# Smaller pieces of the first weight loads, and another order of VectorE's work in the mixture stage

## What was changed

The three loads at the start of the program are cut into pieces of 2 row blocks instead of 4, so that there are 24 transfers instead of 12. In the mixture stage the scaling of chunk c and the alpha chain of chunk c+1 are issued to VectorE ahead of the residual adds of chunk c-1, where they stood behind them, and the scaling stands ahead of the alpha chain. All operations stay the same.

```diff
@@ -436,9 +436,9 @@
-        wsb, twS = load_w("wsb", ws, D, MD)
-        wkb, twK = load_w("wkb", wk, D, QD)
-        wvb, twV = load_w("wvb", wv, D, VD)
+        wsb, twS = load_w("wsb", ws, D, MD, per_dma=2)
+        wkb, twK = load_w("wkb", wk, D, QD, per_dma=2)
+        wvb, twV = load_w("wvb", wv, D, VD, per_dma=2)
@@ -1468,15 +1468,15 @@
             for c in range(NHC):
-                if c >= 1:
-                    x3a = ffn_x3_adds(c - 1)
-                if c + 1 < NHC:
-                    av_tok[c + 1] = ffn_alpha(c + 1)
                 alsc = alscb[c % 2]
                 vw = vop(lambda v, c=c, alsc=alsc: v.tensor_tensor(
                     vxwb.ap(0, 128, 0, KR), vxsb.ap(0, 128, c * KR, KR),
                     alsc.ap3(0, 128, KE, [[1, KE], [0, R]]), ALU.mult),
                     waits=[av_tok[c], vxwb_free] + vxwb.birth)
+                if c + 1 < NHC:
+                    av_tok[c + 1] = ffn_alpha(c + 1)
+                if c >= 1:
+                    x3a = ffn_x3_adds(c - 1)
                 for k0 in range(0, KRC, 4):
```

## What the kernel has to compute

```python
q = to_heads(hidden_states @ Wq, DK)
k = to_heads(hidden_states @ Wk, DK)
v = to_heads(hidden_states @ Wv, DV)
s = jnp.clip(to_heads(hidden_states @ Ws, M), CLAMP_MIN, CLAMP_MAX)
...
h = jax.nn.relu(jnp.einsum('bsd,de->bse', x, W1) + b1)
alpha = jax.nn.softmax(jnp.einsum('bse,ek->bsk', h, W2) + b2, axis=-1)
vx = jnp.einsum('krd,bsd->bskr', V, x)
uvx = jnp.einsum('kdr,bskr->bskd', U, vx)
out = jnp.einsum('bsk,bskd->bsd', alpha, uvx)
...
x = _layernorm(x + ffn(x))
```

## The kernel as it stood

| what | value |
|---|---|
| time, median of 2 runs | 1939.02 us (1932.54 to 1945.51) |
| time of the profiled execution | 1930.2 us |
| its span, slowest core (3) | 1928.5 us |
| spans of the eight cores | 1919.4 to 1928.5 us |
| TensorE busy | 1311.0 us, 68% |
| VectorE busy | 532.4 us, 28% |
| ScalarE busy | 409.1 us, 21% |
| mean granted TensorE clock | 0.771 of full speed |
| TensorE waiting for wsb, wkb, wvb in the first 135 us | 24.2, 17.1 and 33.4 us |

### One profiled run, no edit

The page is one execution under the profiler, slowest core; times in us unless marked ns, Lnnn a source line. Parts: engine busy times, 40 slices in busy tenths (PEclk is TensorE's granted clock), DMA queues, the critical chain, the costliest instruction groups (busy, mean ns, idle before and its releaser), DMA issues.

```text
span 1928.5 us, 18686 instructions; the slowest of 8 cores (1919.4 to 1928.5 us)
## 1 busy us (share of the span) xinstructions
PE 1311.0 (68%) x6800; PEld 645.8 (33%) x6800; DVE 532.4 (28%) x886; ACT 409.1 (21%) x552; POOL 221.3 (11%) x208
## 2 busy tenths in 40 slices
PE   2449898978995545688585648968555477859552
PEld 0114444434443333333242213424333333324220
DVE  2013323242002222344331262000222234351134
ACT  0000000000114444321110122102444432020013
POOL 2000000000002111341100001100111144110000
PEclk7669998989995555689787868989555578879676
DMA  9950100003405000466965329971400055992502
GB/s 171 174 97 22 37 30 23 22 27 81 67 1 88 1 1 1 69 107 132 218 109 88 48 47 234 168 114 20 68 1 1 1 88 88 197 176 44 87 1 87
DMA packets 61322, 146.24 MB, mean 76 GB/s; under 512 B 7344, under 2 KB 11824, under 8 KB 55856
## 3 DMA queue, kind: packets, MB, share of 16 engines
q0 software_dynamic: 54608, 102.90, 34.9%
q1 hardware_dynamic: 5472, 33.76, 5.3%
q10 hardware_dynamic: 1152, 8.39, 1.1%
HBM read 237.45 MB, written 8.39 MB: 127 GB/s over the span
## 4 chain that ended last, share of the span: by engine, by line
PE 50%; DVE 15%; DMA 12%; ACT 9%; issue 6%; POOL 4%; another core or an unknown queue 3%; DVEq 1%; ACTq 0%; POOLq 0%
PE fb L245 48%; DMA wob<-wo 4%; DMA w1b<-w 3%; DMA wvb<-wv 3%; PE tb L245 3%; DMA wkb<-wk 2%; POOL wbf L265 2%; ACT rbuf L265 1%; DVE x1bufs L265 1%; DVE msq L265 1%; DVE xmf L265 1%; ACT wrw L265 1%; ACT cfm L265 1%; DVE sm L265 1%
## 5 line engine op out<-in xcount | busy, mean ns | idle before, releaser
L245 PE MATMUL fb<-w1b,x2fm 128*128 128x512 bf16 x512 | 129.1, 414 | 33.6 <-DMA w1b<-w 33.6
L245 PE MATMUL fb<-wvb,xpf 128*128 128x512 bf16 x512 | 119.7, 396 | 33.4 <-DMA wvb<-wv 33.4
L245 PE MATMUL fb<-wob,ofm 128*128 128x512 bf16 x512 | 121.9, 403 | 18.6 <-DMA wob<-wo 18.6
L245 PE MATMUL fb<-wgb,xmf 128*128 128x512 bf16 x512 | 129.1, 418 | 2.8 <-DVE psf L265 2.8
L245 PE MATMUL fb<-wvb,xmf 128*128 128x512 bf16 x512 | 116.2, 390 | 15.7 <-DMA wvb<-wv 15.7
L265 DVE TENSOR_TENSOR okb<-fb,rbuf 128x256 f32<-128x256 f32 x32 | 13.6, 424 | 307.8 <-ACT rbuf L265 168.8
L245 PE MATMUL fb<-wsb,xpf 128*128 128x512 bf16 x256 | 72.1, 449 | 36.4 <-DMA wsb<-ws 24.2
L245 PEld LDWEIGHTS fb<-w1b,x2fm 128*128 128x128 bf16 x512 | 51.9, 104 | 103.8 <-issue 55.1
L245 PEld LDWEIGHTS fb<-wvb,xpf 128*128 128x128 bf16 x512 | 51.2, 101 | 99.2 <-issue 44.7
L265 DVE TENSOR_TENSOR s1f<-s1f,fb 64x256 f32<-64x256 f32 (+1 forms) x48 | 24.1, 502 | 209.2 <-PE fb L245 207.5
L245 PEld LDWEIGHTS fb<-wob,ofm 128*128 128x128 bf16 x512 | 52.3, 103 | 87.3 <-issue 39.0
(11 more groups left out here) (149 smaller groups left out, 1895.0 us busy)
## 6 DMA issues: line engine op xcount, KB each, us to landing
strip<-x_main SPq DMA_DIRECT2D x24, 1024.0 KB, 10.2
wgb<-wg POOLq DMA_DIRECT2D x16, 1024.0 KB, 20.1
wob<-wo POOLq DMA_DIRECT2D x16, 1024.0 KB, 22.1
w1b<-w POOLq DMA_DIRECT2D x16, 1024.0 KB, 24.0
wsb<-ws POOLq DMA_DIRECT2D x8, 1024.0 KB, 24.5
strip<-x_pre SPq DMA_DIRECT2D x8, 1024.0 KB, 7.7
wkb<-wk POOLq DMA_DIRECT2D x8, 1024.0 KB, 40.4
wvb<-wv POOLq DMA_DIRECT2D x4, 2048.0 KB, 72.0
```

The lines of the kernel that those rows point to most:

```text
L245: t.matmul(o, l, r, start=a, stop=b, is_transpose=(True if tpp else None)))
```

## Timing with the edit

The kernel now needs 1.3% less time.

| what | before | after |
|---|---|---|
| time, median | 1933.39 us (10 runs) | 1909.49 us (11 runs) |
| ratio of the times | | 0.9872, 95% interval 0.9854 to 0.9889 |
| span of the profiled execution, slowest core | 1928.5 us (core 3) | 1909.3 us (core 0) |
| mixture stage, from the first alpha operation to the start of the operation behind the last statistics, mean of 8 cores and 2 halves | 58.9 us | 49.8 us |
| last piece of wvb awaited until, mean of 8 cores | 126.6 us | 124.1 us |

The changed kernel is 1.3% faster by the ratio, 24.7 us of 1933.4. Slow runs, in which one die lags behind the other, are left out of the ratio.

A forecast was written before the change was run, and what follows sets the result against it. The prediction took TensorE's wait for weights to bound the start and the chain through VectorE to bound the mixture stage. It summed 1939 - 22 (mixture) - 1 (start) = 1916 us, range 1902 to 1933.

The forecast's parts named there:

- the term of the mixture: Mixture stage: scaling and alpha ahead of the adds shorten the chain through VectorE, saving 11 us per half, 22 in both.
- that of the start: Loads at the start: smaller pieces leave 4 instead of 8 matmuls behind the last byte, saving about 1 us.
- the times from product to product: Mixture stage: steps to the second, third and fourth product of 8.6, 10.5 and 9.0 us, saving 4.3, 2.5 and 2.2.
- The last byte comes when it came: Loads at the start: halving the pieces moves no byte, so the last piece of wvb still lands at about 128 us.
- The strongest way to a slower kernel: Start: smaller pieces leave DMA engines short of queued work; a third more, 43 us, would give about 1960 us.
- The passing on of the first half's gain: After the first half's mixture stage: its 11 us are passed on if the next stage's weights have landed.

## Looking back

### Why the prediction was right

The forecast was 1916 us, 23 us less than 1939; measured were 1909.5 us, 24.7 us or 1.3% less than the kernel before (ratio 0.9872). Of the 6.5 us between the two times 5.6 lie in the start of the sum: 1939 was the median of two runs of the kernel before, ten gave 1933.4. Direction and mechanism were right. That the difference came within 2 us is in part luck: the term of the mixture was too high, that of the start too low, and some 3 us of the gain are in neither.

**The main cause is that VectorE now scales the next chunk's values, and computes the alpha after them, before it adds the previous product to the residual.** The forecast said that transposes and copy would so run beside the product and the adds. They do: the mixture stage shrank from 58.9 to 49.8 us per half, 18 us in both, and with the new order alone, on the old loads, the kernel ran at 0.989 of the time before (0.9816 to 0.9963), 21 us less. The scaling ahead of the adds alone gave 0.9898, the alpha chain ahead alone 0.9954. The first takes scaling, transposes and copy off the path. The second takes the 2.1 us of the alpha chain out from between adds and product and frees ScalarE: with the scaling alone ahead, ScalarE's copy to vxwf, for which the product waits, stands behind an exponential that waits for the adds, and the product started 2.1 us after the adds instead of 0.15.

**The mis-sized term: 11 us per half were forecast, 9.1 came, and 8.0 on the two profiled cores, which the following compares.** The forecast set the times from product to product at 8.6, 10.5 and 9.0 us. They were 9.6, 10.8 and 9.65 us (the first from the traced start less one matmul of 0.43 us that the trace lacks), 1.9 us more. The last product, which the forecast left out, took 6.6 us instead of 5.2 and cost 1.3 us more. The first product came 1.7 us sooner instead of 2.1, because its copy waits on ScalarE for the next exponential. In the other direction, the forecast read the old steps as 13 and 11.2 us where they were 13.30 and 11.45, and so counted 0.6 us too little.

Most of this comes from one assumption: the product was to stay as long as before, 5.5 to 5.8 us. It took 6.5 us, because the granted clock during it was 0.54, nearly all at the 1.2 GHz level, where it had been 0.63 to 0.69. With seven useless matmuls ahead of each product but the first, the clock in the products of the profiled core was 1.00, the 2.4 GHz level, the product took 3.6 us, and the stage 47.7 us in the mean: 11.2 us less than before, what had been forecast, though by products shorter than the forecast's. The Trainium skill, "TensorE: Matmul & The Clock Gate", section "HAM oscillation — how this bites in real kernels", describes bursts of matmuls between waits that each start at the lower clock. The trace agrees: in the old order and in the new the product starts with a matmul each 0.43 us, behind 3.16 us of idling in the new one, and with 1.3 to 1.9 us of idling ahead of it it took 3.6 us. But idling alone does not order the three: in the old order it was 4.2 to 6.2 us, then four transposes and 0.9 us more, and the product was granted more clock than in the new one. Why was not tested. Nor is the low clock certain in the new order: with it alone one core's products took 5.3 and 3.6 us in one half and 6.4 and 6.5 us in the other.

**The other mis-sized term: 1 us was forecast for the start, 3 to 4 came.** "The last byte comes when it came" was the step that failed. On one chip the kernel with the small pieces waited for the last piece of wvb until 120.6 us, three kernels with the large ones until 123.0 to 123.8 us, 2.8 us later in the mean; the 4 matmuls fewer behind it gave 0.7 us more, where about 1 was forecast. A part of the earlier landing is the rate: 182 GB/s in the first 48 us against 179 (means of 8 cores) are 0.16 MB, 0.9 us. What brings the rest stays open; the order of the transfers changed with their size, since four to eight small pieces were on their way at a time instead of up to eight large ones, and no run parts the two. The gain holds up to the first mixture stage, which began 3.4 us earlier. Over the whole kernel this part alone measured 0.9981 (0.9952 to 1.0011), which can't be told from nothing.

**The strongest way to a slower kernel did not happen.** It was that smaller pieces, each waiting for one before it, starve the DMA engines. They were busy for 0.97 of the first 48 us both before and after. The Trainium skill, "DMA: Bandwidth & Descriptors", section "Bandwidth", advises transfers of 1 MiB or more, from times measured on a single core. Halving the pieces of wsb and wkb from 1 MiB (as written to SBUF) cost no rate here, 182 GB/s per core against 179, with four or more of them in flight on all eight cores; the trace does not bear the rule out in that case.

**The passing on of the first half's gain was forecast on a condition and held.** The condition was that the next stage's weights have landed. With the new order alone the cores were 10.1 us ahead at the end of the first half's stage and 9.3 us ahead when the second half's began (medians, against the kernel with the old order and the smaller pieces on the same chip; by the means 8.4 and 10.5).

Together 18 us of the mixture and 3 to 4 us of the start make 22 of the 24.7 us; the remaining 3 us or so are not located, and the interval of the ratio, 21 to 28 us, does not call for them.

### What to carry to other kernels

Where an engine works in program order, put the operation that another engine waits for ahead of the one that itself waits for that engine's result; check the queue of every engine in the chain, since here the copy on ScalarE was held by an exponential that belonged to another chunk. Do not take over a product's old duration when the idle times around it change: with the new order the same 16 matmuls took up to 1.3 us longer on the profiled core, at a lower granted clock. Once the order is right, look for the engine that no longer pauses; from the second product on it is VectorE here.

### What the runs showed of the hardware that was not expected

- The same 16 matmuls of 128x512 took 3.6 us at a granted clock of 1.00, 5.2 to 5.6 us at 0.63 to 0.69 and 6.5 us at 0.54, and adding seven useless matmuls ahead of each product but the first shortened the stage by 2.1 us.
- With the order of before, the second product took 5.5 to 6.0 us behind 6.2 us of idling and four transposes; with the new order it took 6.4 to 6.6 us behind 3.2 us of idling in eleven of the sixteen stages, and 5.0 or 3.6 us in the others. The stages of the new order spread from 46.7 to 50.8 us, those of the old one from 58.2 to 60.2 us.
- Twelve transfers more at the start did not slow the loads; the last piece was there 2.8 us earlier, though it was issued at 101 us instead of 47.
